# Attention with a routed feed-forward: how queries, keys, output rows and the first batch's rows are turned

## What was changed

The queries of a group are awaited by pair of heads, with one semaphore for each of the four pairs. The output rows of a group are split, stored and turned some slots sooner, and projected one slot later. The transposes of later batches' normalized rows move eight slots ahead. For the first batch, normalized rows and keys, and for the first group, queries, are turned by TensorE into PSUM and copied to SBUF by ScalarE instead of going through DRAM. The declarations of the semaphores are left out here.

```diff
 
 
     S_SHIFT, S_NORM, S_HI, S_LO, S_STORE, S_TURN, S_LOGITS = [
-        [early] * BG + [late] * (NG - BG) for early, late in ((3, 5), (4, 7), (5, 9), (6, 11), (7, 12), (9, 15), (12, 26))]
+        [early] * BG + [late] * (NG - BG) for early, late in ((3, 5), (4, 7), (5, 9), (6, 11), (9, 12), (9, 15), (12, 26))]
     KV_AT = [12 + 6 * g for g in range(BG)]
     KV_AT += [base[g - BG] + 38 for g in range(BG, NG)]
+
+    EARLY_K_TURN, EARLY_Q_TURN = 9, 11
     Q_AT = [12 + 6 * j for j in range(GT)]
     for t in range(GT, NT):
         Q_AT.append(max(base[0] + 1, base[t // GT - 1] + 16 * (t % GT) - 2))
...
             O_TURN.append(at + 4)
             O_PROJECT.append(at + 7)
         else:
-            O_SPLIT.append(base[g + 1] + 12 + 4 * j)
-            O_TURN.append(base[g + 1] + 30)
-            O_PROJECT.append(base[g + 1] + 35 + 8 * j)
+            O_SPLIT.append(base[g + 1] + 11 + 3 * j)
+            O_TURN.append(base[g + 1] + 24)
+            O_PROJECT.append(base[g + 1] + 36 + 8 * j)
     C_AT = [base[XG + 1] + 20 + 13 * t if t < EARLY else O_SPLIT[t] + 8 if t // GT in BY_PE else
-            base[t // GT + 1] + 33 + 12 * (t % GT) for t in range(NT)]
+            base[t // GT + 1] + 34 + 12 * (t % GT) for t in range(NT)]
     C_ORDER = sorted(range(NT), key=lambda t: C_AT[t])
     C_SEQ = {t: i for i, t in enumerate(C_ORDER)}
     R_AT = S_AT[-1] + S_LOGITS[-1] + 2
...
 
             def statistics(g):
                 X = xT_of(g)
+                for half in range(2 if g < BG else 0):
+                    yield from clock.at(S_AT[g] + S_TURN[g] + half)
+                    bank, free = side.take(s_turned_copied, 2 * g + half + 1)
+                    where["xT", g, half] = bank
+                    if free:
+                        pe.wait_ge(*free)
+                    pe.wait_ge(s_lo, g + 1)
+                    pe.wait_ge(dve_const, 4)
+                    view = bank.bitcast(F16)
+                    n = 0
+                    for k in range(2):
+                        for c in range(DC):
+                            for j in range(2):
+                                t = nc.tensor.transpose(view[:, n * P:(n + 1) * P],
+                                                        s_hl[g % 2][:, 2 * half + j, k, c * P:(c + 1) * P],
+                                                        ident16[:, :])
+                                n += 1
+                    t.then_inc(s_turned, 1)
                 yield from clock.at(S_AT[g] + S_LOGITS[g])
                 bank, free = side.take(s_logits, g + 1)
                 where["logits", g] = bank
                 if free:
                     pe.wait_ge(*free)
-                pe.wait_ge(x_turned, 16 * 2 * DC * (g + 1))
+                if g < BG:
+                    pe.wait_ge(s_turned_copied, 2 * (g + 1))
+                else:
+                    pe.wait_ge(x_turned, 16 * 2 * DC * (g - BG + 1))
                 pe.wait_ge(wr_split, 3)
                 for j in range(GT):
                     for kind, parts in ((0, 3), (1, 2)):
...
 
             def await_xT(g):
                 if g < BG:
-                    pe.wait_ge(x_turned, 16 * 2 * DC * (g + 1))
+                    pe.wait_ge(s_turned_copied, 2 * (g + 1))
                 else:
                     pe.wait_ge(xT_loaded, 16 * 2 * DC * (g - BG + 1))
 
...
                                                  skip_group_check=True)
                             n += 1
                 t.then_inc(kv_projected, 1)
+                if g < BG:
+                    yield from clock.at(KV_AT[g] + EARLY_K_TURN)
+                    bank, free = side.take(kT_copied, g + 1)
+                    where["kT", g] = bank
+                    if free:
+                        pe.wait_ge(*free)
+                    pe.wait_ge(k_lo, g + 1)
+                    view = bank.bitcast(F16)
+                    for k in range(2):
+                        for j in range(GT):
+                            t = nc.tensor.transpose(view[:, (k * GT + j) * P:(k * GT + j + 1) * P],
+                                                    khl[:, j, k, :, :].rearrange("p a b -> p (a b)"), ident16[:, :])
+                    t.then_inc(k_turned_early, 1)
 
             def prepare_q(t_id):
                 g, j = divmod(t_id, GT)
...
                                              start=(n == 0), stop=(n == 3 * DC - 1))
                         n += 1
                 t.then_inc(q_projected, 1)
+                if t_id < GT:
+                    yield from clock.at(Q_AT[t_id] + EARLY_Q_TURN)
+                    bank, free = side.take(qT_copied, t_id + 1)
+                    where["qT", t_id] = bank
+                    if free:
+                        pe.wait_ge(*free)
+                    pe.wait_ge(q_lo, t_id + 1)
+                    view = bank.bitcast(F16)
+                    for h in range(H):
+                        t = nc.tensor.transpose(view[:, h * P:(h + 1) * P],
+                                                qhl[:, h // 2, h % 2, :, :].rearrange("p a b -> p (a b)"),
+                                                ident16[:, :])
+                    t.then_inc(q_turned_early, 1)
 
             def project_out(t_id):
                 g, j = divmod(t_id, GT)
...
 
             def scores(n):
 
-                for _, g, _, kb in halves(n):
-                    pe.wait_ge(qT_loaded, 16 * H * (g + 1))
-                    pe.wait_ge(kT_loaded, 16 * 2 * (BG * (g // BG) + kb // GT + 1))
+                for _, g, h, kb in halves(n):
+                    if g == 0:
+                        pe.wait_ge(qT_copied, GT)
+                    else:
+                        pe.wait_ge(qT_loaded[h // 2], 16 * 2 * g)
+                    if g < BG:
+                        pe.wait_ge(kT_copied, kb // GT + 1)
+                    else:
+                        pe.wait_ge(kT_loaded, 16 * 2 * (BG * (g // BG - 1) + kb // GT + 1))
                 if n == CUT:
                     pe.wait_ge(gelued, FG * FC)
                 pe.wait_ge(exped, n - 1)
...
                                          bias=shift[:, j:j + 1]).then_inc(s_normed, 1)
                 yield from clock.at(S_AT[g] + S_HI[g])
                 act.wait_ge(s_normed, GT * (g + 1))
+                act.wait_ge(s_turned, 2 * min(g - 1, BG))
                 act.wait_ge(s_stored[i], 16 * (g // 2))
                 cast(s_hl[i][:, :, 0, :], x_of(g)[:, :, :]).then_inc(s_hi, 1)
+                for half in range(2 if g < BG else 0):
+                    yield from clock.at(S_AT[g] + S_TURN[g] + half)
+                    act.wait_ge(s_turned, 2 * g + half + 1)
+                    cast(xT_of(g)[:, :, half * 2 * P:(half + 1) * 2 * P],
+                         where["xT", g, half].bitcast(F16).rearrange("p (k c) -> p k c", k=2 * DC)
+                         ).then_inc(s_turned_copied, 1)
 
             def route():
                 yield from clock.at(R_AT + 13)
...
                 for j in range(GT):
                     nc.scalar.activation(kv_f[:, j, :], where["kv", g][:, j * W:(j + 1) * W], ACT.Copy,
                                          scale=rstd[:, g, 1, j:j + 1]).then_inc(kv_copied, 1)
+                if g < BG:
+                    yield from clock.at(KV_AT[g] + EARLY_K_TURN)
+                    act.wait_ge(k_turned_early, g + 1)
+                    cast(kT[0][:, :, g * GP:(g + 1) * GP], where["kT", g].bitcast(F16).rearrange(
+                        "p (k c) -> p k c", k=2)).then_inc(kT_copied, 1)
 
             def prepare_q(t_id):
                 g, j = divmod(t_id, GT)
...
                                      scale=rstd[:, g, 1, j:j + 1]).then_inc(q_squared, 1)
                 yield from clock.at(Q_AT[t_id] + 6)
                 act.wait_ge(q_scaled, t_id + 1)
-                act.wait_ge(q_stored, 16 * t_id)
+                act.wait_ge(q_turned_early, min(t_id, GT))
+                act.wait_ge(q_stored, 16 * (t_id - GT) if t_id > GT else 0)
                 cast(q_his, q_n[:, :, :].rearrange("p (a b) n -> p a b n", b=2)).then_inc(q_hi, 1)
+                if t_id < GT:
+                    yield from clock.at(Q_AT[t_id] + EARLY_Q_TURN)
+                    act.wait_ge(q_turned_early, t_id + 1)
+                    cast(qT[0][:, :, j * P:(j + 1) * P], where["qT", t_id].bitcast(F16).rearrange(
+                        "p (h c) -> p h c", h=H)).then_inc(qT_copied, 1)
 
             def project_out(t_id):
                 g, j = divmod(t_id, GT)
...
                                         ALU.mult).then_inc(k_scaled, 1)
                 twice = k_n[:, :, :].unsqueeze(2).to_broadcast([P, GT, 2, DH])
                 dve.wait_ge(k_scaled, g + 1)
-                dve.wait_ge(k_stored, 16 * g)
+                dve.wait_ge(k_turned_early, min(g, BG))
+                dve.wait_ge(k_stored, 16 * (g - BG) if g > BG else 0)
                 nc.vector.tensor_copy(khl[:, :, 0, :, :], twice).then_inc(k_hi, 1)
                 dve.wait_ge(k_hi, g + 1)
```

(44 more changed lines are left out.)

## The program it belongs to

```
x = L0_attn_x                         # 4 x 2048 x 256, float32
xn = layernorm(x)
s = attention(xn):                    # 8 heads of 64, one key/value head shared by them
    q, (k, v) = layernorm(xn) * g @ Wq, ... @ Wkv
    q, k = 4 * q / |q|, 4 * k / |k|   # per head
    o = softmax(q k^T) v;  out = layernorm(o @ Wout) * g_out
f = top-2 of 8 experts with a capacity of rows each: gelu(x w1 + b1) w2 + b2, weighted, summed
out = x + s * silu(f)
```

## Where the time went without the edit

| quantity | value |
|---|---|
| median time | 3059.5 us |
| profiled execution, its own time | 3053.28 us |
| its span in the profile | 3051.5 us |
| TensorE matmul busy | 2654.9 us (87%) |
| VectorE busy | 2047.9 us (67%) |
| ScalarE busy | 1730.2 us (57%) |
| mean granted TensorE clock | 0.947 |

### Profiler output for the unedited kernel

The page is one execution under the profiler, slowest core; times in us unless marked ns, Lnnn a source line. Parts: engine busy times, 40 slices in busy tenths (PEclk is TensorE's granted clock), DMA queues, the critical chain, the costliest instruction groups (busy, mean ns, idle before and its releaser), DMA issues.

```text
span 3051.5 us, 136100 instructions
## 1 busy us (share of the span) xinstructions
PE 2654.9 (87%) x62917; PEld 1840.8 (60%) x62917; DVE 2047.9 (67%) x3077; ACT 1730.2 (57%) x2243; POOL 616.6 (20%) x428
## 2 busy tenths in 40 slices
PE   2888978988787899999999999998888879888896
PEld 1565655655554566666666666676555556565564
DVE  5788977889756684334334333368888878888786
ACT  3666756655544465545545545456665646566563
POOL 2111111112667510000000000002222232332202
PEclk7999999999989899999999999999999989999997
DMA  5344445322644322222323231112223332222311
GB/s 150 103 123 119 140 102 139 87 69 62 171 115 130 105 60 63 65 67 80 79 56 75 82 78 53 46 41 66 77 81 86 89 82 82 67 78 82 77 46 47
DMA packets 434410, 260.79 MB, mean 85 GB/s; under 512 B 309736, under 2 KB 397744, under 8 KB 433840
## 3 DMA queue, kind: packets, MB, share of 16 engines
q1 hardware_dynamic: 421552, 218.52, 27.6%
q0 software_dynamic: 12288, 33.57, 3.7%
HBM read 65.32 MB, written 115.34 MB: 59 GB/s over the span
## 4 chain that ended last, share of the span: by engine, by line
PE 59%; SPq 13%; DVE 13%; issue 6%; DMA 6%; ACT 3%; another core or an unknown queue 1%; POOL 0%; DVEq 0%; POOLq 0%; ACTq 0%
PE bank L651 13%; PE pair L583 13%; PE pair L637 12%; PE bank L611 10%; DVE arena L1147 7%; PE bank L622 6%; SPq L1346 4%; SPq L1389 4%; PE bank L566 2%; PE bank L528 2%; SPq L1320 2%; SPq L1308 1%; DMA att<-o_rows 1%; DMA qT<-q_rows 1%; ACT arena L794 1%
## 5 line engine op out<-in xcount | busy, mean ns | idle before, releaser
L794 ACT ACTIVATE arena<-pair 128x1024 f32<-128x1024 f32 (+1 forms) x1032 | 1043.4, 1017 | 698.6 <-PE pair L583 660.3
L1147 DVE TENSOR_TENSOR arena<-arena 128x1024 bf16<-128x1024 f32 (+1 forms) x1032 | 1223.1, 1212 | 293.6 <-ACT arena L794 277.7
L583 PE MATMUL pair<-qT,kT 64*128 64x512 f16 x6144 | 879.5, 387 | 112.4 <-DMA qT<-q_rows 98.5
L611 PEld LDWEIGHTS bank<-vhl,arena 64*128 64x128 bf16 x32768 | 751.4, 96 | 355.6 <-issue 68.9
L611 PE MATMUL bank<-vhl,arena 64*128 64x65 bf16 (+1 forms) x32768 | 857.1, 192 | 75.8 <-issue 30.6
L622 PE MATMUL bank<-vhl,arena 64*128 64x65 bf16 x16384 | 619.0, 192 | 39.7 <-issue 19.6
L622 PEld LDWEIGHTS bank<-vhl,arena 64*128 64x128 bf16 x16384 | 414.0, 95 | 51.2 <-issue 25.6
L801 ACT ACTIVATE h_f<-pair,b1T 128x512 f32<-128x512 f32 x320 | 219.0, 684 | 381.6 <-PE pair L637 381.1
L1196 POOL TENSOR_TENSOR q_small<-q_small,minus_half 128x8 f32<-128x8 f32 x64 | 141.6, 2213 | 1431.9 <-DVE q_small L1051 1431.7
L651 PE MATMUL bank<-w_hl,arena 128*128 128x256 bf16 x3840 | 426.9, 273 | 0.4
L583 PEld LDWEIGHTS pair<-qT,kT 64*128 64x128 f16 x6144 | 244.9, 95 | 295.4 <-issue 97.3
(11 more groups left out here) (174 smaller groups left out, 1452.2 us busy)
## 6 DMA issues: line engine op xcount, KB each, us to landing
routed_rows<-h_f SPq DMA_DIRECT2D x80, 256.0 KB
expert_rows<-att SPq DMA_DIRECT2D x40, 512.0 KB, 2.8
q_rows<-qhl SPq DMA_DIRECT2D x64, 256.0 KB
raw<-in_L_ffn_w SPq DMA_DIRECT2D x32, 512.0 KB
o_rows<-o_hl SPq DMA_DIRECT2D x56, 256.0 KB
xn_rows<-s_hl SPq DMA_DIRECT2D x16, 512.0 KB, 3.1
xT_out<-xn_rows SPq DMA_DIRECT2D x64, 128.0 KB
w_lo<-in_L_attn_x SPq DMA_DIRECT2D x64, 128.0 KB
```

Source lines behind the costliest of these rows:

```text
L583: t = nc.tensor.matmul(into, kT[g // BG % 2][rows, k_part, keys], qT[g % 2][rows, h // 2 * 2 + q_part, :], start=(k_part + q_part == 0), s ...
L611: nc.tensor.matmul(bank[:, at:at + width], p_top[rows, s, cols, 1], V[rows, kb, of:of + width], start=(kb == 0 and qb == 0 and turn == 0 a ...
L794: nc.scalar.activation(p_f32[:, n % NP, columns(n)], pairs[n % 2][:, columns(n)], ACT.Exp).then_inc(exped, 1)
L1147: nc.vector.tensor_tensor(p_lo[:, n % NP, c], p_f32[:, n % NP, c], p_top[:, n % NP, c, 1], ALU.subtract).then_inc(lowed, 1)
```

## On the chip

The kernel now needs 4.7% less time.

The changed kernel took 2915.3 us (median of 8 runs, 2898.8 to 2925.2) against 3057.4 us for the kernel before (8 runs): ratio 0.9529, 95% interval 0.9502 to 0.9556. The profiled execution took 2920.75 us, with a span of 2918.9 us.

What follows compares the result with a forecast made beforehand. TensorE was taken to set the pace, stalling in order on transposing transfers, with VectorE nearly as full. 65 + 60 + 15 + 30 - 40 = 130 us, so 3059.5 to about 2930 us, range 2870 to 2995.

Steps and rivals of the forecast that it cites:

- The queries, 65 of 72 us gone: At group boundaries, TensorE's first score awaits two query transposes instead of eight; 65 of 72 us of stalls go.
- The output rows, 60 of 78.8 us gone: At the output projection, transposes six slots sooner and projection one later remove 60 of 78.8 us of TensorE stalls.
- The start, 15 us: At the kernel's start, TensorE's transposes and ScalarE's copies replace the way through memory; about 15 us gained.
- Slow matmuls after a stall, 30 us given back: TensorE runs slowly after each stall, so fewer stalls give back perhaps 30 us of matmul time.
- VectorE, nearly as full, gives 40 us back: VectorE, nearly as full as TensorE, comes into the way; TensorE's 19 us of waits for it grow by some 40 us.
- The way to the other side: Earlier output transposes block SyncE's queue and query stores; 14 boundaries each stall 3 us longer, some 3100 us; slower 0.04.

## Looking back

### Why the time fell as forecast, and where the forecast missed

The main cause of the gain is that TensorE no longer stands at each group's boundary for two sets of transposing transfers, the next group's queries and the last group's output rows. In the second half of attention (groups 9 to 16) these waits fell from 94.5 us to none, the clock granted to TensorE rose from 0.94 to 1.00, and the stage went from 993.9 to 893.1 us. The remedies are two: queries awaited by pair of heads, and output rows turned some slots sooner, with projection and combining one slot later. With both undone and the rest of the change kept, the stage took 990.5 us again.

- *The queries, 65 of 72 us gone* (a score step waits for eight transposes of 1.3 us where it needs two). The size was right: in the trace all are gone. Awaiting the queries as a whole again, alone, made the ratio to the kernel before 0.966 instead of 0.953, some 40 us. But the wait by pair is not the whole cause. With both remedies undone the second half's waits for queries were 55.4 us; with the queries still awaited as a whole but the output rows and the combining at their new slots they were 23.1 us; with the queries awaited by pair but the old slots, 10.5 us. The forecast did not see this second remedy. In the old slots a load for the combining, which waits for VectorE, stood ahead of the eight query transposes in SyncE's queue, and at five of seven boundaries they were issued 9.6 to 10.0 us after the last store of queries; with the combining one slot later it came behind them, and they were issued after 2.0 to 4.0 us. The traces show this order; the one-slot move was not tried by itself.
- *The output rows, 60 of 78.8 us gone* (seven slots of slack against a mean stall of 6 us). The size was near: 4.8 us are left in one wait. The old slots of output rows and combining, alone, cost as much as the queries, 0.966. The reason given was weaker than it looked. The forecast took a step for 4.3 us, from 512 steps; attention has 1024, and eight groups of 64 steps took 993.9 us, 1.9 us a step. Seven slots were thus some 14 us, not 30: still above the mean stall of 6 us and as much as the longest of 13.9 us, so the term held, with some luck. The two terms were also summed as if independent, which by the queries above they are not.
- *The start, 15 us.* The first exponential came 20.4 us sooner, but the split is another: with the first batch turned through DRAM as before and the rest of the change kept, it came 8.9 us sooner, since by pair the first scores, too, await two transposes of 1.3 us and not eight. TensorE's transposes and ScalarE's copies brought 11.5 us. TensorE's transposes of normalized rows took a median of 253 or 244 ns for a block of 128x128, by the buffer in PSUM, and a transfer, which turns 512 rows or four such blocks, holds SyncE's queue for about 1.26 us, 0.32 us a block. The Trainium skill, "VectorE: DVE Perf Modes", section "The three transpose paths", gives 390 ns for a 128x128 transpose of bf16 by TensorE and 1309 ns by DMA. The trace agrees that TensorE's is the shorter, but in the queue the two lie closer here than these figures. The way through DRAM adds a store of 2.9 to 3.2 us and, after the last transpose, 2.8 us until it has landed.
- *Slow matmuls after a stall, 30 us given back.* Right in kind, somewhat mis-sized: TensorE's matmul busy time fell by 23 us in the second half and did not fall in the first, where the mean granted clock stayed at 0.94. Over the whole span it fell by 11 us (2654.9 to 2644.2 us), with 13 us of new transposes in the later figure. Before the change, six score matmuls took 1.46 us just after a stall, at a granted clock of 0.50, and 0.65 us some steps later, at 1.00. The Trainium skill, "TensorE: Matmul & The Clock Gate", section "What's actually happening", says that TensorE runs at 1.2 GHz when it has been idle and at 2.4 GHz when busy; the trace agrees, with a ratio of 2.2 between these two rows, and a granted clock of 1.00 where the long stalls are gone.
- *VectorE, nearly as full, gives 40 us back.* This step failed: the size was not far off, the cause was another. TensorE's waits for VectorE's split of the exponentials grew from 19.0 to 48.2 us, but in the second half, where VectorE rose from 83% to 92% busy (827 of 994, then 825 of 893 us), they fell, 12.7 to 9.0 us. Fullness cost nothing more there. In the first half (groups 1 to 8) these waits grew by 33 us because VectorE itself stood still: in the first five groups its statistics waited for the loads of input rows, 39.6 us in 6 waits against 12.9 us in 2 before. Each time transposing transfers stood ahead of the load in SyncE's queue. In the longest it was the output rows', moved to an earlier slot (13.2 us of transposes, then the load, then 11.8 us of VectorE idle ended by it); in the others the queries' or the normalized rows'. So the earlier output slots explain one wait and not all: with the output rows at their old slots VectorE still waited 32.2 us in 5, and why the others grew is open. With that load issued six slots sooner all these waits vanished, the first five groups took 595.3 us against 618.4 for the changed kernel beside it, and the kernel 2907 against 2932 us.
- *Where the gain falls.* The sum spread it over both halves. By stage it is 20 us at the start, 11 in the first half and 101 in the second. In the first five groups about 41 us of waits for queries and output rows fell to 5 us, yet the stage got only 6 us shorter: TensorE's waits for VectorE's split came up there, 32.0 us where there were none, and those for ScalarE's exponential rose from 5.6 to 14.9 us.
- *The way to the other side*, a slower kernel because earlier output transposes block SyncE's queue for query stores, did not occur as told: no query came late. But at one place the queue was blocked for another transfer, the load of input rows. The forecast knew the hazard and put it at the wrong customer.

The total, 130 us forecast and 142 to 144 measured, is so close in part by luck. It hides that some of the first half's gain was lost to the late loads of input rows, and that the second half gave more than its part.

Open: the earlier transposes of later batches' rows and the combining one slot later were never tried alone. And with the wait by pair and the output slots undone, the kernel was timed 1.7% under the kernel before, more than the 24 us between their profiles account for. The second half of kernels that keep both remedies took 893 to 907 us in four profiles, without a wait that singles out the difference.

### What to carry to other kernels

An in-order engine that needs one of many transfers should wait for that one: here, two of eight transposes were enough, and six of 1.3 us each no longer stood before a group's first scores. Before a transfer is moved to another slot of a shared queue, list what it now precedes and what it now follows, and ask which engine stands for that. Here a load moved by one slot let eight transposes go some 7 us sooner, and eight transposes moved six slots sooner held a load back, so that the new stall appeared at another engine than the one removed. And read gains by stage: a total that comes out as forecast can be made of several errors.

### What the runs showed that was not expected

VectorE at 92% busy over 893 us held TensorE up for 9 us only, with its waits short (1.1 us at most) and a lag of five steps between scores and weighting. A busy share in the nineties alone did not show a limit; in the first five groups, where VectorE was 83% busy, its one wait of 12 us for a load was followed by a TensorE wait of 9.5 us, as much as all of these together.
